# Routed results added into the accumulator by the gathering DMA, scaled at eviction, with the shared tasks dealt out

**Trace summary.** The page is one execution under the profiler, slowest core; times in us unless marked ns, Lnnn a source line. Parts: engine busy times, 40 slices in busy tenths (PEclk is TensorE's granted clock), DMA queues, the critical chain, the costliest instruction groups (busy, mean ns, idle before and its releaser), DMA issues.

```text
span 1447.5 us, 29255 instructions
## 1 busy us (share of the span) xinstructions
PE 1322.4 (91%) x8754; PEld 1164.7 (80%) x8754; DVE 961.8 (66%) x2024; ACT 723.5 (50%) x1664; POOL 609.6 (42%) x571
## 2 busy tenths in 40 slices
PE   5999999999999798998999999999789988888883
PEld 4888888888888677787788888888678888888883
DVE  5666666666677868687876666666686643466548
ACT  2555555555555445454445555555345554455441
POOL 4644526436351722213052644521005564554557
PEclk9999999999999899999999999999999998999897
DMA  3355443563442350000011211020558998999853
GB/s 122 114 170 173 132 152 116 167 206 117 134 148 99 130 191 15 19 12 21 11 51 38 69 43 59 32 76 11 180 175 320 395 368 281 338 395 397 303 172 89
DMA packets 120184, 218.55 MB, mean 151 GB/s; under 512 B 9504, under 2 KB 91424, under 8 KB 120096
## 3 DMA queue, kind: packets, MB, share of 16 engines
q1 hardware_dynamic: 56688, 132.58, 26.5%
q10 hardware_dynamic: 51120, 51.26, 10.5%
q0 software_dynamic: 12288, 33.57, 6.7%
HBM read 121.42 MB, written 95.94 MB: 150 GB/s over the span
## 4 chain that ended last, share of the span: by engine, by line
PE 70%; DVE 12%; issue 7%; DMA 4%; ACT 3%; POOL 2%; SPq 1%; another core or an unknown queue 0%; ACTq 0%; DVEq 0%; POOLq 0%
PE ps_s L734 7%; PE ps_s L736 7%; PE ps_s L735 7%; PE ps_t L794 6%; PE ps_x L734 5%; PE ps_x L736 5%; PE ps_x L735 5%; PE ps_z L734 5%; PE ps_z L736 5%; PE ps_z L735 5%; PE ps_t L734 3%; PE ps_s L928 2%; PE ps_t L736 2%; PE ps_t L735 2%; PE ps_t L940 2%
## 5 line engine op out<-in xcount | busy, mean ns | idle before, releaser
L1054 ACT ACTIVATE prob<-ps_s,neg_max 128x128 f32<-128x128 f32 (+7 forms) x256 | 189.6, 742 | 299.4 <-DVE neg_max L1242 292.3
L1257 DVE TENSOR_TENSOR pT_lo<-ps_t,pT_hi 128x512 fp32r<-128x512 f32 (+2 forms) x320 | 191.5, 602 | 66.4 <-ACT pT_hi L1070 58.4
L1242 DVE TENSOR_REDUCE neg_max<-ps_s 128x1 f32<-128x128 f32 (+7 forms) x256 | 188.9, 750 | 10.7 <-PE ps_s L785 9.1
L794 PE MATMUL ps_t<-ident,prob 128*128 128x128 f32 x1152 | 180.8, 275 | 15.5 <-DVE pT_lo L1257 9.4
L1070 ACT ACTIVATE pT_hi<-ps_t 128x512 fp32r<-128x512 f32 (+2 forms) x320 | 165.0, 535 | 51.4 <-PE ps_t L794 48.4
L632 POOL DMA_INDIRECT xs<-xn,slots x128 | 126.2, 986 | 149.5 <-PE ps_z L736 105.3
L794 PEld LDWEIGHTS ps_t<-ident,prob 128*128 128x128 f32 x1152 | 140.7, 141 | 49.6 <-DVE pT_lo L1257 15.4
L559 POOL TENSOR_TENSOR a_hi<-raw_a,zero 128x512 fp32r<-128x512 f32 x32 | 33.4, 1043 | 284.6 <-PE ps_x L736 258.0
L734 PE MATMUL ps_s<-k_hi,q_hi 128*128 128x512 f32 (+2 forms) x384 | 148.4, 386 | 0.8 <-DVE k_lo L1237 0.4
L734 PE MATMUL ps_s<-ring,a_hi 128*128 x384 | 115.7, 301 | 23.4 <-issue 12.4
L736 PE MATMUL ps_s<-k_hi,q_lo 128*128 128x512 f32 (+2 forms) x384 | 133.6, 348 | 0.0
(11 more groups left out here) (278 smaller groups left out, 3877.5 us busy)
## 6 DMA issues: line engine op xcount, KB each, us to landing
ring<-ws SPq DMA_DIRECT2D x60, 768.0 KB
ws<-split_to SPq DMA_DIRECT2D x34, 768.0 KB, 4.1
xs<-taken SPq DMA_DIRECT2D x16, 1536.0 KB, 10.1
xq<-xs ACTq DMA_DIRECT2D x48, 512.0 KB
xs<-yq ACTq DMA_DIRECT2D x48, 512.0 KB
raw<-experts_dram SPq DMA_DIRECT2D x34, 384.0 KB, 4.6
raw_a<-w_a_dram SPq DMA_DIRECT2D x15, 512.0 KB, 10.4
raw_o<-w_o_dram SPq DMA_DIRECT2D x31, 128.0 KB
```

Source lines behind the costliest of these rows:

```text
L794: last = pe.transpose(bank[:, j * P:(j + 1) * P], prob[c][:, j, n * P:(n + 1) * P], ident[:, :])
L1054: act.activation(prob[c][:, j, 0:width(r)], ps_s[r % 2][:, 0:width(r)], ACT.Exp, bias=neg_max[:, r:r + 1], accum_out=row_sum[:, c, j:j + 1 ...
L1242: dve.tensor_reduce(neg_max[:, r:r + 1], ps_s[r % 2][:, 0:width(r)], AX.X, ALU.max, negate=True).then_inc(s_max, 1)
L1257: dve.tensor_tensor(lo, ps_t[m % 2][:, j * P:], hi.bitcast(F32), ALU.subtract).then_inc(s_bank_free, 1)
```

**Old kernel.**

| what | value |
|---|---|
| time, median of 3 runs | 1448.52 us (1443.53 to 1452.34) |
| profiled execution, its own time | 1449.22 us |
| its span | 1447.5 us |
| mean granted PE clock | 0.972 |
| PE busy | 1322.4 us (91%) |
| DVE busy | 961.8 us (66%) |
| ACT busy | 723.5 us (50%) |
| POOL busy | 609.6 us (42%) |
| chain that ended last | PE 70%, DVE 12%, issue 7%, DMA 4% |

**Computes.**

```python
x = x + attention(layernorm(x))
# the mixture, on xn = layernorm(x) of 2 x 1024 tokens
topk_idx, topk_w = route(xn)             # 8 of 32, inside 4 of 8 groups; weights sum to 2.5
coeff = zeros(T, 32).at[arange(T)[:, None], topk_idx].add(topk_w)
for g, u, d, c in experts:
    acc += c[:, None] * ((silu(xn @ g.T) * (xn @ u.T)) @ d.T)
shared = (silu(xn @ shared_gate.T) * (xn @ shared_up.T)) @ shared_down.T
out = x + acc + shared
```

**Modification.**

- A row of `xs` grows from 256 to 272 floats: beside the normalized row travel the token's 8 coefficients and 8 slot numbers. For each four tiles VectorE compares the slot numbers with the row's own slot and sums the matching coefficient; ScalarE uses it as the scale when it evicts the result, now in two halves.
- The gather names an add and writes into `acc` itself. The 62 buffers and VectorE's 128 multiply-adds are gone. The gather of choice `k` into a tile waits for that of choice `k - 1` into the same tile.
- The shared weights have a place of their own and are loaded once; the ring starts with experts alone.
- Four shared tasks stand first, and then one after each five routed ones, until the 16 are used up (after routed task 60 of 96).
- Routing work of the second sequence, woven into the first tasks, is put in at three items a step and not two.

```diff
-TASKS = [("s", 0, NT), ("m", 0, PT), ("m", 1, PT), ("s", 1, NT)]
+LEAD, EVERY = 4, 5
...
-YQ, XQ, GATHERS = 4, 4, 62
+YQ, XQ, ROW = 4, 4, D + 2 * TOPK
...
+def dealt():
+    shared = [("s", b, i) for b in range(B) for i in range(NT)]
+    result = shared[:LEAD]
+    del shared[:LEAD]
+    for u in range(B * PT):
+        result.append(("m", *divmod(u, PT)))
+        if u % EVERY == EVERY - 1 and shared:
+            result.append(shared.pop(0))
+    return result
...
-        for at in (1, 3) if n < 12 else (2,):
+        for at in (1, 3, 5):
...
-        def gather(b, i):
-            t, k = gathered(i)
-            n = (b * NT * TOPK + i) % GATHERS
+        def gather(b, k, t):
+            tile = b * NT + t
+            if k == 0:
+                pool.wait_ge(s_y_add, tile + 1)
+            else:
+                pool.wait_ge(s_gather[tile], 16 * k)
             pool.indirect_dma_start(
-                yg[n], None, xs[b],
-                bass.IndirectOffsetOnAxis(ap=slots[b][:, t, k:k + 1], axis=0)).then_inc(s_yg[n], 16)
+                acc_rows[:, tile, :], None, xs[b],
+                bass.IndirectOffsetOnAxis(ap=slots[b][:, t, k:k + 1], axis=0),
+                compute_op=ALU.add).then_inc(s_gather[tile], 16)
...
-                    if i >= GATHERS:
-                        pool.wait_ge(s_acc, i - GATHERS + 1)
                     behind_task(GATHER_FROM + i // 2)
-                    gather(b, k * NT + t)
+                    gather(b, k, t)
...
-                act.activation(yq[q % YQ][:, u % 2 * NQ:(u % 2 + 1) * NQ], ps_y[g % 2],
-                               ACT.Copy).then_inc(s_y_out, 1)
+                act.wait_ge(s_yc, q + 1)
+                for j in range(2):
+                    n = u % 2 * 2 + j
+                    act.activation(yq[q % YQ][:, n * D:(n + 1) * D], ps_y[g % 2][:, j * D:(j + 1) * D],
+                                   ACT.Copy, scale=yc[q % YQ][:, n:n + 1]).then_inc(s_y_out, 1)
...
+        def result_coeff(q):
+            first = q % (PT // 2) * 4
+            here = slot_here[:, first:first + 4].unsqueeze(2).to_broadcast([P, 4, TOPK])
+            if q >= YQ:
+                dve.wait_ge(s_y_out, 4 * (q - YQ) + 4)
+            dve.tensor_tensor(match, xq[q % XQ][:, :, D + TOPK:], here, ALU.is_equal).then_inc(s_matched, 1)
+            dve.wait_ge(s_matched, 2 * q + 1)
+            dve.tensor_tensor(part, match, xq[q % XQ][:, :, D:D + TOPK], ALU.mult).then_inc(s_matched, 1)
+            dve.wait_ge(s_matched, 2 * q + 2)
+            dve.reduce_sum(yc[q % YQ], part, AX.X).then_inc(s_yc, 1)
...
-        def combine(b, i):
-            t, k = gathered(i)
-            at = b * NT * TOPK + i
-            dve.wait_ge(s_yg[at % GATHERS], 16 * (at // GATHERS) + 16)
-            last_write(b, t, s_acc, at + 1)
-            to = acc[:, b * NT + t, :]
-            dve.scalar_tensor_tensor(to, yg[at % GATHERS], ck[b][:, t, k:k + 1], to,
-                                     ALU.mult, ALU.add).then_inc(s_acc, 1)
```

More of the change, by code:

```diff
@@ L99, with routed_at @@
 NTASK = NS + B * PT
-TASKS = [("s", 0, NT), ("m", 0, PT), ("m", 1, PT), ("s", 1, NT)]
+LEAD, EVERY = 4, 5
 TAIL = 36
-COMBINE = NT + PT + 6
-YQ, XQ, GATHERS = 4, 4, 62
+YQ, XQ, ROW = 4, 4, D + 2 * TOPK
 SCATTER_FROM, GATHER_FROM = 15, 15 + NT * TOPK // 2
[L107 to L112, removed]
+def dealt():
[7 more added lines that the diff above has]
+    return result
+TASKS = dealt()
 def is_rows(g):
-    return NT <= g < NT + B * PT
+    return g < NTASK and TASKS[g][0] == "m"
+def routed_at(u):
+    return TASKS.index(("m", *divmod(u, PT)))
 def step_items(n):
@@ L130, in after_attention @@
     extra += [("G", 1, n) for n in range(10)] + [("K", 1, 0), ("Q", 1, 0)]
-    extra += [("K", 1, n) for n in range(1, 7)] + [("J", 1, 0), ("Z", 1, 0)]
-    extra += [("K", 1, n) for n in range(7, 19)]
+    extra += [("K", 1, n) for n in range(1, 13)] + [("J", 1, 0), ("Z", 1, 0)]
+    extra += [("K", 1, n) for n in range(13, 19)]
     result = [extra.pop(0), ("B", 0, 0)]
@@ L144, in tail_items @@
 def tail_items():
[L147 to L155, removed]
+    return [item for n in range(TAIL, NTASK) for item in step_items(n)]
 def woven(order, extra):
@@ L235, in norm_of @@
     return half + B * NC if order in (ROUTE, LAST) else half
-def gathered(i):
-    return i % NT, i // NT
 def scored(k):
@@ L265, in build @@
     ws = nc.dram_tensor("ws", [EX, P, WC], F32, kind="Internal").ap()
-    xs = [nc.dram_tensor(f"xs_{b}", [TILES * P, D], F32, kind="Internal").ap() for b in range(B)]
-    acc = sb("acc", [P, B * NT, D])
+    xs = [nc.dram_tensor(f"xs_{b}", [TILES * P, ROW], F32, kind="Internal").ap() for b in range(B)]
+    acc_rows = sb("acc", [P, B * NT, ROW])
+    acc = acc_rows[:, :, 0:D]
     xT_hi = sb("xT_hi", [P, ND, B * S], F32R)
@@ L274, in build @@
     zero, neg_half = sb("zero", [P, 1]), sb("neg_half", [P, 1])
-    xn = sb("xn", [P, NT, D])
+    xn_rows = sb("xn", [P, NT, ROW])
+    xn, x_coeff, x_slot = xn_rows[:, :, 0:D], xn_rows[:, :, D:D + TOPK], xn_rows[:, :, D + TOPK:]
+    slot_here = sb("slot_here", [P, TILES])[:, :]
+    match, part = [sb(w, [P, 4, TOPK])[:, :, :] for w in ("match", "part")]
+    yc = [sb(f"yc{n}", [P, 4])[:, :] for n in range(YQ)]
     stats, mv = sb("stats", [P, 2, BC, 6]), sb("mv", [P, 2, BC, 2])
@@ L289, in build @@
     score, biased = sb("score", [P, NT, E]), sb("biased", [P, NT, E])
+    slot_int = flat(score)[:, 0:TILES].bitcast(mybir.dt.int32)
     pair_a, pair_b, group = sb("pair_a", [P, NT, G]), sb("pair_b", [P, NT, G]), sb("group", [P, NT, G])
     rank, kept = sb("rank", [P, NT, G]), sb("kept", [P, NT, G])
-    best, taken = sb("best", [P, NT, 8]), sb("taken", [P, NT, E])
+    best, blank = sb("best", [P, NT, 8]), sb("blank", [P, ROW])[:, :]
+    taken = blank[:, 0:NT * E].rearrange("p (t e) -> p t e", e=E)
     total, inv_total = sb("total", [P, NT]), sb("inv_total", [P, NT])
@@ L298, in build @@
     slots = [sb(f"slots{b}", [P, NT, TOPK], mybir.dt.int32) for b in range(B)]
-    ck = [sb(f"ck{b}", [P, NT, TOPK]) for b in range(B)]
     tiles, base, end = sb("tiles", [P, E]), sb("base", [P, E]), sb("end", [P, E])
@@ L311, in build @@
     with ExitStack() as attention:
-        prob = [sb(f"prob{c}", [P, BC, NQ * (c + 1)], F32, attention) for c in range(NC)]
+        split_to = [sb(f"split_to{n}", [P, WC], F32R, attention) for n in range(2)]
+        raw = [sb(f"raw{n}", [P, WH], F32, attention) for n in range(2)]
+        prob = [[sb(f"prob{c}_{j}", [P, width(c * BC + j)], F32, attention)[:, :] for j in range(BC)] for c in range(NC)]
         pT_hi = [sb(f"pT_hi{n}", [P, NQ], F32R, attention) for n in range(3)]
         pT_lo = [sb(f"pT_lo{n}", [P, NQ], F32R, attention) for n in range(3)]
-        split_to = [sb(f"split_to{n}", [P, WC], F32R, attention) for n in range(2)]
-        raw = [sb(f"raw{n}", [P, WH], F32, attention) for n in range(2)]
         v_hi = [sb(f"v_hi{a}", [P, NT, DH], F32R, attention) for a in range(2)]
@@ L332, in build @@
     with ExitStack() as routing:
-        sb("below_split", [P, 6 * S + 6 * NQ], F32, routing)
         room_b0 = [sb(f"room{n}", [P, S], F32, routing) for n in range(3)]
@@ L336, in build @@
         expT_b0 = sb("expT", [E, S], F32, routing)
+    shared = [sb(f"shared{n}", [P, WC], F32R)[:, :] for n in range(SI // I)]
     ring_cols = sb("ring", [P, RING * WC], F32R)
     ring = [ring_cols[:, n * WC:(n + 1) * WC] for n in range(RING)]
[L341 to L349, removed]
+    room_b1 = [sb(f"late_room{n}", [P, S]) for n in range(3)]
+    xq = [sb(f"xq{n}", [P, 4, ROW])[:, :, :] for n in range(XQ)]
     xs_hi, xs_lo = [[t[:, n * NQ:(n + 1) * NQ] for n in range(2)] for t in (a_hi, a_lo)]
@@ L391, in build @@
     s_route, s_seen, s_slots, s_tables = sem("route"), sem("seen"), sem("slots"), sem("tables")
+    s_coeff = sem("coeff")
     s_zeroed, s_xs = sem("zeroed"), [sem(f"xs{b}") for b in range(B)]
@@ L399, in build @@
     s_y, s_y_out, s_y_add = sem("y"), sem("y_out"), sem("y_add")
+    s_y_shared, s_shared = sem("y_shared"), sem("shared")
     s_ys = [sem(f"ys{n}") for n in range(YQ)]
-    s_yg, s_acc = [sem(f"yg{n}") for n in range(GATHERS)], sem("acc")
+    s_gather = [sem(f"gather{t}") for t in range(B * NT)]
+    s_own, s_matched, s_yc = sem("own"), sem("matched"), sem("yc")
     s_need = sem("need")
@@ L418, in build, with done @@
     X_TOKENS = X0 + X_LAST + count_of(LAST, ("Y", 2 * NC - 1, ND - 1)) + 1
+    def done(g):
+        what, b, i = TASKS[g]
+        return (s_y, 2 * (b * PT + i) + 2) if what == "m" else (s_y_shared, b * NT + i + 1)
     def y_done(b, t):
-        return 2 * NT + b * TILES + t
+        return b * TILES + t
     block = ctx.enter_context(nc.Block())
@@ L468, in pair @@
                     to = rows.rearrange("(i t p) d -> i p t d", i=PAIRS, p=P)[now]
-                    sp.dma_start(to, flat(taken).unsqueeze(1).to_broadcast([P, TILES // PAIRS, D]))\
```

(133 more changed lines are left out.)

**Estimate beforehand.** Bound by PE and DMA mixed, VectorE at the end. Last routed task 1408 us, plus 19 for moved shared tasks (1427), less 9 and 4: PE near 1414; gathers 13 past it, landing and output 7: 1434 us, between 1412 and 1462.

**Outcome.** New time over old: 1.0376, so slower.

The changed kernel takes 1501.8 us (median, 1499.16 to 1504.4) against 1448.1 us before: a ratio of 1.0376, 95% interval 1.0357 to 1.0396, so it is 54 us slower. The profiled execution has a span of 1496.5 us, before 1447.5.

The account below looks back on a forecast made before the run.

Parts of the forecast that it names:

- a tail of 40 gathers at 1.25 us each, 50 us in all: At the end on GpSimd: 40 gathers left 37 us ahead of the last routed task, running 13 us past PE's end.
- the way to the other side: Final gathers: adding takes GpSimd or DMA queues half as long again, 75 us for 40, about 1460 us; slower overall 0.28.
- PE's end near 1414: End of PE's work: 1427 us after moving eight shared tasks, less 9 us idle PE and 4 for freer VectorE.
- The gain from 1160 to 1250 us: Mid-kernel, where PE idles with DMA near its share: 9 us of idle PE given back.
- the 15.6 us of idle PE: PE's idle time between 1160 and 1250 us, 7.6 and 8.1 us, of which 9 us was to be regained.
- the adding gather has to read `acc` as well: In the gathers: the add brings an extra read of the accumulator, with no size given.

**Why the prediction was wrong.**

The forecast was 1434 us (1412 to 1462), faster; the measured time is 1501.8 us, slower by 54 us.

**The main cause.** A gather that adds occupies GpSimd for 1.54 us and not 0.95, with a gap of 0.30 us to the next, and at the end 56 of them stand in a row from 1387 to 1491 us, while PE is done at 1434. PE ended at 1436 before the change, so all that was lost lies behind PE's end. With half of the second sequence's gathers left out the kernel took 1464.2 us. With gathers that copy and GpSimd kept busy by a scratch write, so that they came every 1.85 us, it took 1502.1 us, although PE ended 23 us sooner; at a spacing of 1.55 us, with PE's end within 2 us of that, it took 1469.9 us. GpSimd's time per gather, times the gathers still to be issued when their rows are stored, is what sets the end. An estimate from these rows: at the copying gather's 1.25 us the 56 would have needed 70 us and the end would lie near 1463 us, so the price makes some 33 us of the loss, and the rest is their late start.

**The step that failed: a tail of 40 gathers at 1.25 us each, 50 us in all.** The tail was rightly put on GpSimd, but both factors were mis-sized. The price was taken from gathers that copy; at 1.85 us each the 40 would have needed 74 us. It had been named as the way to the other side ("half as long again", 1460 us): the measured spacing is 1.85 against 1.25, just that, but it was forecast as the less likely case, and with 40 gathers it still falls 42 us short. For 56 were left over, not 40: the time at which stored rows let the gathers go was kept at its old place. The second sequence's choice 1 began at 1338.3 us before and at 1387.4 after. Gathers go when routed tasks are stored, and shared tasks dealt out ahead of them push routed tasks back: routed task 75 was task 83 in the old order and is task 91 in the new one, and VectorE's product of gate and up for it came at 1326.1 us before and 1371.8 after. Task 83 of the new order itself came 22 us later than that of the old, and the eight tasks more took 24 us. With copying gathers every 1.55 us, where PE was not held up, choice 1 began at 1363.5 us, when its rows were stored, 25 us later than before; so some 25 us are left to the order and the rest of the change, and the other 24 go with the add. What covered the tail before, eight closing shared tasks that need no gather, was spent earlier.

**PE's end near 1414: it was 1434.** The gain from 1160 to 1250 us came, 7.3 of the 15.6 us of idle PE. But the sum left out a loss at either side of it. At the start, with three routing items a step, PE was busy for 27.6 of 40 us from 1050 to 1090 (before 33.7, and 33.6 again with two items a step), and task 16 came 17.5 us later than before. This did not set the end: by task 64 only 1.7 us of it were left, and with the routing work back at two items a step alone the kernel took 1504.1 us. And from 1270 to 1345 us PE was busy for 51.6 of 75 us (before 67.8), while ScalarE took up to 7.9 us to issue one of its DMAs. With copying gathers at the same spacing PE was busy for 71.5 there and ScalarE's issues took at most 2.1 us: these 20 us come with the add. That "the adding gather has to read `acc` as well" stood in the prediction without a price.

How the add holds up ScalarE's DMA is argued and not shown. With it GpSimd's queue had 24576 packets, with copying gathers 12288 for the same 35.67 MB. The Trainium skill, DMA: Bandwidth & Descriptors, section "Queues, rings and completion order", says that each DMA engine takes turns between the queues it has work for, a packet at a time. That fits the longer issues beside twice the packets, but no run here shows the turns. The queue's share of the DMA engines was 11.3% with the add and 7.0% without. The Trainium skill, Collectives: The Full Stack, section "The bandwidth ceiling: the fold count and why AG ≠ RS ≠ AR", says of ReduceScatter that it is slower because its add needs "two source reads". The larger share points the same way, though no run here separates a second read from the smaller packets.

**What held.** VectorE's 128 multiply-adds went and 27 us of small operations came, none of them on the chain at the end. The longer row does not make the gather dear: with copying gathers and the long row a gather took 0.95 us.

**What stays open.** With copying gathers as they are, one every 1.25 us, the kernel took 1496.7 us, because PE and ScalarE slowed while gathers ran in bursts and PE ended at 1480. Why they slow was not tried. Nor did any run put the old order of the tasks back, so its share of the late gathers is read from traces alone.

**What to carry to other kernels.**

Moving an operation from a busy engine into the DMA does not make it free: price it on the engine that issues it, from a row of that very form, and multiply by how many are left when the last input is there. Work that fills a hole in the middle may have been what covered the tail; before it is dealt out, look at when it makes the inputs of the last stage ready. When an experiment that removes a suspected cost changes nothing, look in its trace for a new limit before dropping the theory; here a copying gather alone gave 5 us, and 0.3 us less per gather, with PE left undisturbed, gave 32 us.

**What the runs showed of the hardware.**

- An adding gather of 128 rows of 1088 B took GpSimd 1.54 us and a copying one 0.95. With 32 adding gathers left out, GpSimd's queue had 4608 packets fewer, so 144 belong to an adding gather; with all 128 adds turned into copies it had 12288 fewer, 96 a gather, so 48 belong to a copying one. The core's packets under 2 KB fell by 16384 with that, 128 a gather, and those of 2 to 8 KB rose by 4096, 32 a gather.
- In long rows of copying gathers or scatters every 1.25 to 1.27 us PE and ScalarE slowed. Beside 16 such gathers, from 1411 to 1431 us, PE was busy for 9.8 of 20.1 us and ScalarE for 3.1; in the 15.9 us behind them, without a gather, for 13.4 and 10.7. Beside 14 scatters PE waited 13.4 us. In the kernel before, six gathers at 1.25 us (1338 to 1346 us) left PE busy for 6.5 of 7.4 us. With one every 1.55 us PE was busy for 32.5 of 34.4 us from 1378 to 1412. Why is open.
- ScalarE's issue of a plain DMA, 0.4 us in most rows before 1220 us, took up to 7.9 us (median 3.0 for seven loads, 4.2 for six stores, from 1270 to 1345 us) while an adding gather ran every 1.85 us beside the loads of the expert weights; beside copying gathers at that spacing it took at most 2.1 us.
